# Expert results stored in place order and gathered at the end, in place of a scatter per tile (two-layer early-fusion block, one core)

## The chip, the cores and the metric

One core of a Trainium2 chip runs the whole block. The metric is the device time of one execution in microseconds (us). Engines are TensorE (PE; its weight loads are PEld), VectorE (DVE), ScalarE (ACT), GpSimd (POOL) and SyncE (SP); SPq and POOLq stand for the queues of transfers that SP and GpSimd issue.

## What is computed

An image is cut into patch tokens, a class token and 512 text tokens are joined to them (4 sequences of 549 tokens, 256 features), and two layers follow: gated linear attention and a routed mixture of experts, then linear attention and a flat mixture of experts. The change lies in the routed mixture:

```python
logits = x_flat @ gate_W
gates = jax.nn.softmax(logits, axis=-1)
tk_g, tk_i = jax.lax.top_k(gates, 2)
tk_g = tk_g / (jnp.sum(tk_g, axis=-1, keepdims=True) + 1e-08)
cw = jnp.sum(jax.nn.one_hot(tk_i, 8) * tk_g[..., None], axis=1)
out = x_flat
for e in range(8):
    h = jax.nn.relu(x_flat @ W1[e] + b1[e])          # 256 -> 512
    out = out + cw[:, e:e + 1] * (h @ W2[e] + b2[e])  # 512 -> 256
```

x_flat is the layer-normed residual, and out is added to the residual.

## The kernel before

Five stages follow each other with a barrier of all engines between them: tokens, gated linear attention, sparse experts, linear attention, flat experts. The change touches the third, `stage_sparse_experts`, and its helper `Route`. Sequences are padded to 550 tokens, so there are 2200 tokens in 18 tiles of 128 (the last has 24).

The stage normalizes the tokens and stores them to a DRAM tensor `x_dram` (lines 1505 to 1512), while weights are loaded and split into a high and a low part. `Route.choose` (lines 1300 to 1383) picks two experts for each token and gives each of the 4400 (token, choice) pairs a place: places are sorted by expert, and each expert's part is padded to whole tiles of 128. That makes at most SLOTS = 42 tiles of places. `pos` holds, for each token and choice, its place; an inversion on TensorE gives for each place its pair, from which `token` (the row of x_dram to fetch) and `dest` (the row of z_dram to write, 2 x token + choice, or a spare row for an empty place) are made; `expert` holds the expert of each tile.

Then the loop over the 42 tiles t runs on all engines, each with its own order written out by hand:

- GpSimd gathers the 128 rows of x for tile t with one indirect transfer (`gather`, line 1550; three buffers, so gather t + 3 waits for TensorE's transpose of tile t). In the same program order it scatters the results: `scatter(t)` (line 1555) waits for y of tile t and writes its 128 rows of 1 KB to their rows of `z_dram` by an indirect transfer. In iteration t it issues gather t + 3, then scatter t - 2.
- SP (lines 1524 to 1531) reads the expert number of tile t into a register, waits for the bias add of tile t - 2, loads the expert's first bias row, broadcast to 128 partitions (b1, 256 KB, two buffers), waits for y of tile t - 2 and loads the second bias row (b2, 128 KB, two buffers).
- TensorE turns x of a tile (line 1748), multiplies by W1 (lines 67 to 69 under `go_up`), turns the hidden rows (line 1765) and multiplies by W2 (`go_down`).
- ScalarE makes the high parts (lines 1605, 1611). VectorE adds b1 (line 1684), makes the low parts (lines 1688, 1676), and adds b2 to make y (`finish`, line 1697; three buffers y, so y of tile t waits until the scatter of tile t - 3 has landed). In iteration t it does add_bias(t), split_hidden(t - 1), split_x(t + 2), finish(t - 2).

After the loop SP waits for all scatters and loads, for each of the 18 tiles of tokens, the pairs of result rows (256 KB, plain; line 1538) into one of six buffers z. VectorE adds both rows, weighed, to the held residual (lines 1717 and 1720), TensorE turns the sum (line 1803) and ScalarE copies it to h (line 1623). With that the stage ends.

Of the kernel before, what the change touches and what calls it, by code (L numbers as in the profile page):

```python
# [6 lines left out]
F32 = mybir.dt.float32  # L7
# [8 lines left out]
P = 128  # L16
# [1180 lines left out]
class Route:  # L1197
# [7 lines left out]
    def __init__(self, nc, m, sb, sem, gate_w):  # L1205
# [27 lines left out]
        self.slot = sb("gate_slot", [P, SLOTS], BF16)  # L1233
        self.spare = sb("gate_spare", [P, SLOTS])
        self.which = sb("gate_which", [P, 2, TILES, 2], BF16)
        (self.high, self.val, self.empty, self.n_after) = (
            sb(f"gate_{n}", [P, SLOTS]) for n in ("high", "val", "empty", "n_after"))
        (self.dest, self.from1, self.token, self.expert) = (
            sb(f"gate_{n}", [P, SLOTS], I32) for n in ("dest", "from1", "token", "expert"))
        self.loaded = sem("gate_loaded")  # L1240
# [12 lines left out]
        self.expert_ready = sem("gate_expert_ready")  # L1253
        self.dest_ready = sem("gate_dest_ready")
        self.cw_ready = sem("gate_cw_ready")

    def constants(self, pool):
        nc = self.nc
        made = [0]

        def link(ins):
            made[0] += 1
            ins.then_inc(self.const_chain, 1)
            pool.wait_ge(self.const_chain, made[0])

        nc.gpsimd.memset(self.valid[:], 1.0)
        nc.gpsimd.memset(self.ones[:], 1.0)
        nc.gpsimd.memset(self.one8[:], 1.0)
        nc.gpsimd.memset(self.not_below[:], -1.0)
        nc.gpsimd.iota(self.rank[:], [[0, TILES], [-1, E]], base=E, channel_multiplier=0, allow_small_or_imprecise_dtypes=True)  # L1270
        nc.gpsimd.iota(self.lane[:], [[1, P]], base=0, channel_multiplier=0, allow_small_or_imprecise_dtypes=True)
        nc.gpsimd.iota(self.slot[:], [[1, SLOTS]], base=0, channel_multiplier=0, allow_small_or_imprecise_dtypes=True)
        nc.gpsimd.iota(self.spare[:], [[TT, SLOTS]], base=2 * NT + 1, channel_multiplier=1, allow_small_or_imprecise_dtypes=True)
        nc.gpsimd.iota(self.which[:, :, :, 0], [[0, 2], [1, TILES]], base=0, channel_multiplier=0, allow_small_or_imprecise_dtypes=True)
        nc.gpsimd.iota(self.which[:, :, :, 1], [[1, 2], [0, TILES]], base=1, channel_multiplier=2, allow_small_or_imprecise_dtypes=True)
        link(nc.gpsimd.memset(self.not_first[:], 1.0))
        link(nc.gpsimd.memset(self.valid[:, TILES - 1:TILES], 0.0))
        nc.gpsimd.affine_select(out=self.not_below[:], in_=self.not_below[:], compare_op=ALU.is_ge, fill=0.0, base=0,
                                pattern=[[-1, P]], channel_multiplier=1)
        nc.gpsimd.memset(self.not_first[:, :, 0:1], 0.0)  # L1280
        link(nc.gpsimd.memset(self.valid[0:REST, TILES - 1:TILES], 1.0))
        for k in range(2):
            last = nc.gpsimd.tensor_tensor(self.which[:, :, :, k], self.which[:, :, :, k], spread(self.valid[:], 1, 2), ALU.mult)
        last.then_inc(self.consts, 1)
# [15 lines left out]
    def choose(self, dve, logits, rstd, places, index, wanted, lanes, weighted):  # L1300
# [80 lines left out]
        nc.vector.tensor_scalar(self.token[:], self.from1[:], 1, None, ALU.logical_shift_right).then_inc(self.token_ready, 1)  # L1381
        link(nc.vector.scalar_tensor_tensor(self.empty[:], self.val[:], 0.0, self.spare[:], ALU.is_equal, ALU.mult))
        nc.vector.scalar_tensor_tensor(self.dest[:], self.val[:], -1.0, self.empty[:], ALU.add, ALU.add).then_inc(self.dest_ready, 1)

# [16 lines left out]
def stage_sparse_experts(nc, m, d):  # L1401
# [8 lines left out]
    with ExitStack() as ctx:  # L1410
# [38 lines left out]
        x_dram = nc.dram_tensor("moe_x_dram", (NT, D), F32, kind="Internal").ap()  # L1449
        z_dram = nc.dram_tensor("moe_z_dram", (2 * NT + SLOTS * TT, D), F32, kind="Internal").ap()  # L1450

# [25 lines left out]
        y_done = sem("y_done")  # L1477
        scattered = [sem(f"scattered{i}") for i in range(3)]
        b1_loaded = [sem(f"b1_loaded{i}") for i in range(2)]
# [7 lines left out]
        def rows(n):  # L1487
            return TT if n < TILES - 1 else REST
# [7 lines left out]
        with nc.Block() as block:  # L1496
            @block.sync
            def _(sp):
# [19 lines left out]
                for g in range(GROUPS):  # L1518
                    store_x(g)
                    if g + 3 < E:  # L1520
                        load_weights(g + 3)
                sp.wait_ge(route.expert_ready, 1)
                sp.wait_ge(route.index_full, 1)
                for t in range(SLOTS):
                    e = sp.value_load(route.expert[0:1, t:t + 1], min_val=0, max_val=E - 1)
                    if t >= 2:
                        sp.wait_ge(hid_done, t - 1)
                    sp.dma_start(b1[t % 2][:], d["L0_ffn_b1"][ds(e, 1)].rearrange("o n -> (o n)").partition_broadcast(P)).then_inc(b1_loaded[t % 2], 16)
                    if t >= 2:
                        sp.wait_ge(y_done, t - 1)  # L1530
                    sp.dma_start(b2[t % 2][:], d["L0_ffn_b2"][ds(e, 1)].rearrange("o n -> (o n)").partition_broadcast(P)).then_inc(b2_loaded[t % 2], 16)
                for i in range(3):
                    sp.wait_ge(scattered[i], 16 * len(range(i, SLOTS, 3)))
                pairs = z_dram[0:2 * NT].rearrange("(n c) d -> n (c d)", c=2)
                for n in range(TILES):
                    if n >= 6:
                        sp.wait_ge(second_added, n - 5)
                    sp.dma_start(z[n % 6][0:rows(n)], pairs[n * TT:n * TT + rows(n)]).then_inc(z_loaded[n % 6], 16)

            @block.gpsimd  # L1540
            def _(pool):
# [10 lines left out]

                def scatter(t):
                    pool.wait_ge(y_done, t + 1)
                    pool.indirect_dma_start(out=z_dram, out_offset=bass.IndirectOffsetOnAxis(ap=route.dest[:, t:t + 1], axis=0),  # L1555
                                            in_=y[t % 3][:], in_offset=None).then_inc(scattered[t % 3], 16)

# [3 lines left out]
                for t in range(NX):  # L1561
                    gather(t)
                pool.wait_ge(route.dest_ready, 1)
                for t in range(SLOTS + 2):
                    if t + NX < SLOTS:
                        gather(t + NX)
                    if t >= 2:
                        scatter(t - 2)

# [57 lines left out]
            def _(dve):  # L1627
# [64 lines left out]
                def finish(t):  # L1692
                    dve.wait_ge(down_full, t + 1)
                    dve.wait_ge(b2_loaded[t % 2], 16 * (t // 2 + 1))
                    if t >= 3:
                        dve.wait_ge(scattered[t % 3], 16 * (t // 3))
                    nc.vector.tensor_tensor(y[t % 3][:], down[t % 2][:, 0:D], b2[t % 2][:], ALU.add).then_inc(y_done, 1)  # L1697
# [14 lines left out]
                for n in range(TILES):  # L1712
                    r = rows(n)
                    dve.wait_ge(z_loaded[n % 6], 16 * (n // 6 + 1))
                    if n >= 3:
# [626 lines left out]
```

## Time and profile before

| | us |
|---|---|
| median of 3 runs (1127.92 to 1132.2) | 1128.01 |
| the profiled execution | 1131.81 |
| its span | 1130.1 |
| loop over tiles and tail of the expert stage, from the first gather to the last copy to h | 507.47 to 832.34 |

| engine | busy us | share |
|---|---|---|
| PE | 818.5 | 72% |
| PEld | 715.6 | 63% |
| DVE | 558.3 | 49% |
| POOL | 356.0 | 32% |
| ACT | 330.1 | 29% |

The span runs from the first to the last instruction of one execution. Starts are in us from the span's start. A group's row gives line, engine, operation, what is written and read, count, then busy us and the mean ns of one, then the idle time of the engine just before these instructions and what ended most of it; "issue" is idle time for which the profile shows no releaser. "DMA to landing" is the time from the start of a transfer's issue until its data has landed. PEclk is the granted clock of TensorE as a share of the full one.

### The profile page before, as it was taken

To read this page: it belongs to the slowest core of one execution; us is meant where nothing else is said; L and a number is where in the kernel's file an instruction comes from. 1 tells how busy PE (TensorE), PEld (TensorE's weight loads), DVE (VectorE), ACT (ScalarE), POOL (GpSimd) and SP (SyncE) were. 2 spreads that over 40 slices of the span, in tenths; PEclk is the share of its full clock that TensorE was granted. 3 is DMA by queue.
4 is the path that set the end of the run, shared out by engine and by line. 5 is a ranking of instruction groups with operands and counts; after the bars stand their busy time and mean duration, and the time that the engine had idled before them with its cause. 6 is when DMAs were issued, how large, how long until landed. Compare 5 with 4: busy or idle time off the path is not lost. (4 is left out here: it accounts for less than half of the span.)

```text
span 1130.1 us, 16168 instructions
## 1 busy us (share of the span) xinstructions
PE 818.5 (72%) x5325; PEld 715.6 (63%) x5325; DVE 558.3 (49%) x1132; ACT 330.1 (29%) x589; POOL 356.0 (32%) x268
## 2 busy tenths in 40 slices
PE   4576889889889896216666656666467998669991
PEld 3276879879889886205555545555326897359991
DVE  3835655655655645782222222222376546725540
ACT  2733333333333333601111111111057461700001
POOL 1512232232232224423222222222125000529990
PEclk9778999999999995557888898888667999889996
DMA  4111210210210106503333333333440000123412
GB/s 122 33 17 55 74 49 24 72 45 29 73 45 28 45 0 215 163 4 98 95 88 98 97 94 90 94 87 84 127 135 1 1 1 1 20 92 116 132 48 72
DMA packets 57668, 78.02 MB, mean 69 GB/s; under 512 B 12140, under 2 KB 39392, under 8 KB 56712
## 3 DMA queue, kind: packets, MB, share of 16 engines
q1 hardware_dynamic: 50908, 63.32, 19.8%
q0 software_dynamic: 4608, 13.11, 3.7%
q10 hardware_dynamic: 2100, 0.90, 0.4%
q8 instruction: 31, 0.51, 0.2%
q14 instruction: 21, 0.17, 0.1%
HBM read 67.17 MB, written 10.15 MB: 68 GB/s over the span
## 5 line engine op out<-in xcount | busy, mean ns | idle before, releaser
L1684 DVE TENSOR_TENSOR moe_hid<-moe_bank,moe_b 128x512 f32<-128x512 f32 x42 | 29.1, 692 | 204.9 <-issue 136.2
L67 PE MATMUL gla_pj<-gla_x_hi,gla_w_lo 128*128 128x274 f32 (+1 forms) x384 | 118.8, 309 | 6.6 <-DVE gla_query_t L855 4.0
L68 PE MATMUL gla_pj<-gla_x_lo,gla_w_hi 128*128 128x274 f32 (+1 forms) x384 | 114.7, 299 | 0.0
L69 PE MATMUL gla_pj<-gla_x_hi,gla_w_hi 128*128 128x274 f32 (+1 forms) x384 | 114.5, 298 | 0.0
L1555 POOL DMA_INDIRECT moe_z_dram<-moe_y,moe_gate_dest x42 | 41.4, 986 | 202.0 <-DVE moe_y L1697 202.0
L1765 PE MATMUL moe_bank<-ident,moe_hid 128*128 128x128 f32 x168 | 32.1, 322 | 92.5 <-DVE moe_hid L1684 92.5
L1611 ACT ACTIVATE moe_hid_hi<-moe_bank 128x512 fp32r<-128x512 f32 x42 | 25.1, 597 | 248.7 <-PE moe_bank L1765 248.7
L2177 POOL TENSOR_TENSOR h<-h,ffn_f_part 128x880 f32<-128x880 f32 x40 | 82.8, 2091 | 25.7 <-DVE ffn_f_part L2203 25.5
L1765 PEld LDWEIGHTS moe_bank<-ident,moe_hid 128*128 128x128 f32 x168 | 20.8, 159 | 109.9 <-DVE moe_hid L1684 109.4
L729 POOL TENSOR_TENSOR gla_query_dec<-gla_query_t,gla_since 128x1100 f32<-128x1100 f32 x16 | 40.6, 2543 | 152.9 <-DVE gla_query_t L855 121.2
L67 PEld LDWEIGHTS gla_pj<-gla_x_hi,gla_w_lo 128*128 128x128 f32 x384 | 76.5, 199 | 8.7 <-DVE gla_query_t L855 4.3
L2203 DVE SCALAR_TENSOR_TENSOR ffn_f_part<-ffn_f_ob,ffn_f_bias,ffn_cw_or_y 128x440 f32<-128x440 f32 x80 | 50.3, 672 | 56.7 <-PE ffn_f_ob L69 46.2
L68 PEld LDWEIGHTS gla_pj<-gla_x_lo,gla_w_hi 128*128 128x128 f32 x384 | 76.4, 199 | 0.0
L69 PEld LDWEIGHTS gla_pj<-gla_x_hi,gla_w_hi 128*128 128x128 f32 x384 | 75.9, 198 | 0.0
L67 PE MATMUL ffn_f_ob<-ffn_x_hi,ffn_f_lo 128*128 128x440 f32 x160 | 59.4, 371 | 9.0 <-DVE ffn_f_part L2203 9.0
L67 PE MATMUL moe_bank<-moe_w_hi,moe_hid_lo 128*128 x168 | 60.7, 361 | 4.5 <-issue 2.1
L69 PE MATMUL ffn_f_ob<-ffn_x_hi,ffn_f_hi 128*128 128x440 f32 x160 | 59.2, 370 | 0.0
L68 PE MATMUL ffn_f_ob<-ffn_x_lo,ffn_f_hi 128*128 128x440 f32 x160 | 59.0, 369 | 0.0
L68 PE MATMUL moe_bank<-moe_w_lo,moe_hid_hi 128*128 x168 | 55.8, 332 | 0.0
L69 PE MATMUL moe_bank<-moe_w_hi,moe_hid_hi 128*128 x168 | 55.7, 331 | 0.0
L1550 POOL DMA_INDIRECT moe_xg<-moe_x_dram,moe_gate_token x42 | 40.8, 971 | 39.3 <-DVE moe_gate_token L1381 20.6
L67 PEld LDWEIGHTS moe_bank<-moe_w_hi,moe_hid_lo 128*128 128x128 f32 x168 | 40.9, 243 | 11.7 <-issue 11.7
(363 smaller groups left out, 2238.2 us busy)
## 6 DMA issues: line engine op xcount, KB each, us to landing
moe_b<-in_L_ffn_b SPq DMA_DIRECT2D x42, 256.0 KB, 3.8
gla_sums<-decay_rows_dram SPq DMA_DIRECT2D x16, 550.0 KB, 5.9
moe_w_raw<-in_L_ffn_W SPq DMA_DIRECT2D x16, 512.0 KB, 5.3
ffn_cw_or_y<-cw_dram SPq DMA_DIRECT2D x7, 1100.0 KB, 5.9
moe_b<-in_L_ffn_b SPq DMA_DIRECT2D x42, 128.0 KB, 2.9
moe_z<-moe_z_dram SPq DMA_DIRECT2D x17, 256.0 KB, 3.7
tok_txt<-in_txt POOLq DMA_DIRECT2D x4, 512.0 KB, 9.9
gla_w_raw<-in_L_attn_Wq SPq DMA_DIRECT2D x8, 256.0 KB, 2.7
```

What stands on the lines that cost most here:

```text
L67: nc.tensor.matmul(out, w_lo, x_hi, start=first, stop=False)
L68: nc.tensor.matmul(out, w_hi, x_lo, start=False, stop=False)
L69: return nc.tensor.matmul(out, w_hi, x_hi, start=False, stop=last)
L729: nc.gpsimd.tensor_tensor(query_dec[s], query_t[s][:], since[s].rearrange("q h c t -> q h (c t)"), ALU.mult).then_inc(query_dec_ready[s], 1)
L1550: pool.indirect_dma_start(out=xg[t % NX][:], out_offset=None, in_=x_dram, in_offset=bass.IndirectOffsetOnAxis(ap=route.token[:, t:t + 1], ...
L1555: pool.indirect_dma_start(out=z_dram, out_offset=bass.IndirectOffsetOnAxis(ap=route.dest[:, t:t + 1], axis=0), in_=y[t % 3][:], in_offset= ...
L1611: nc.scalar.activation(hid_hi[t % 2][:].rearrange("p k t -> p (k t)"), ht[t % 2][:], ACT.Relu).then_inc(hi_done, 1)
L1684: nc.vector.tensor_tensor(hid[t % 2][:], up[t % 2][:], b1[t % 2][:], ALU.add).then_inc(hid_done, 1)
L1765: last = nc.tensor.transpose(ht[t % 2][:, hc * TT:(hc + 1) * TT], hid[t % 2][:, hc * P:(hc + 1) * P], m.ident[:])
L2177: nc.gpsimd.tensor_tensor(m.h[:, :, at], m.h[:, :, at], part[k % 2][:], ALU.add).then_inc(summed, 1)
L2203: nc.vector.scalar_tensor_tensor(part[k % 2][:, kc], ob[k % DEPTH * KC + kc][:, 0:G], bias[:, ds(i * 2 + s, 1), kc], cw[s][:, g * G:(g + 1 ...
```

## The change

y of a tile is no longer scattered. SP stores it by a plain transfer to row t x 128 onward of a DRAM tensor `y_dram`, in the order of places (`store_y`), in the loop right after its wait for y and before the load of b2; the last two stores follow the loop. GpSimd's loop has only the gathers of x. At the end GpSimd waits for all stores and, for each of the 18 tiles of tokens, gathers the first and the second result row of each token by `pos` into the two halves of z (`collect`), 36 indirect transfers in place of SP's 18 plain loads. `dest`, `spare` and `empty` go, with an iota on GpSimd and two instructions on VectorE.

```diff
-        self.spare = sb("gate_spare", [P, SLOTS])
...
-        nc.gpsimd.iota(self.spare[:], [[TT, SLOTS]], base=2 * NT + 1, channel_multiplier=1, allow_small_or_imprecise_dtypes=True)
...
         nc.vector.tensor_scalar(self.token[:], self.from1[:], 1, None, ALU.logical_shift_right).then_inc(self.token_ready, 1)
-        link(nc.vector.scalar_tensor_tensor(self.empty[:], self.val[:], 0.0, self.spare[:], ALU.is_equal, ALU.mult))
-        nc.vector.scalar_tensor_tensor(self.dest[:], self.val[:], -1.0, self.empty[:], ALU.add, ALU.add).then_inc(self.dest_ready, 1)
...
-        z_dram = nc.dram_tensor("moe_z_dram", (2 * NT + SLOTS * TT, D), F32, kind="Internal").ap()
+        y_dram = nc.dram_tensor("moe_y_dram", (SLOTS * TT, D), F32, kind="Internal").ap()
...
+                def store_y(t):
+                    sp.dma_start(y_dram[t * TT:(t + 1) * TT], y[t % 3][:]).then_inc(y_stored[t % 3], 16)
...
                     if t >= 2:
                         sp.wait_ge(y_done, t - 1)
+                        store_y(t - 2)
                     sp.dma_start(b2[t % 2][:], d["L0_ffn_b2"][ds(e, 1)].rearrange("o n -> (o n)").partition_broadcast(P)).then_inc(b2_loaded[t % 2], 16)
-                for i in range(3):
-                    sp.wait_ge(scattered[i], 16 * len(range(i, SLOTS, 3)))
-                pairs = z_dram[0:2 * NT].rearrange("(n c) d -> n (c d)", c=2)
-                for n in range(TILES):
-                    if n >= 6:
-                        sp.wait_ge(second_added, n - 5)
-                    sp.dma_start(z[n % 6][0:rows(n)], pairs[n * TT:n * TT + rows(n)]).then_inc(z_loaded[n % 6], 16)
+                for t in (SLOTS - 2, SLOTS - 1):
+                    sp.wait_ge(y_done, t + 1)
+                    store_y(t)
...
-                def scatter(t):
-                    pool.wait_ge(y_done, t + 1)
-                    pool.indirect_dma_start(out=z_dram, out_offset=bass.IndirectOffsetOnAxis(ap=route.dest[:, t:t + 1], axis=0),
-                                            in_=y[t % 3][:], in_offset=None).then_inc(scattered[t % 3], 16)
+                def collect(n):
+                    if n >= 6:
+                        pool.wait_ge(second_added, n - 5)
+                    for c in range(2):
+                        at = c * TILES + n
+                        pool.indirect_dma_start(out=z[n % 6][0:rows(n), c * D:(c + 1) * D], out_offset=None, in_=y_dram,
+                                                in_offset=bass.IndirectOffsetOnAxis(ap=route.pos[0:rows(n), at:at + 1], axis=0)).then_inc(z_loaded[n % 6], 16)
...
-                pool.wait_ge(route.dest_ready, 1)
-                for t in range(SLOTS + 2):
-                    if t + NX < SLOTS:
-                        gather(t + NX)
-                    if t >= 2:
-                        scatter(t - 2)
+                for t in range(NX, SLOTS):
+                    gather(t)
+                for i in range(3):
+                    pool.wait_ge(y_stored[i], 16 * len(range(i, SLOTS, 3)))
+                for n in range(TILES):
+                    collect(n)
...
                     if t >= 3:
-                        dve.wait_ge(scattered[t % 3], 16 * (t // 3))
+                        dve.wait_ge(y_stored[t % 3], 16 * (t // 3))
...
-                    dve.wait_ge(z_loaded[n % 6], 16 * (n // 6 + 1))
+                    dve.wait_ge(z_loaded[n % 6], 32 * (n // 6 + 1))
```

## Rows read from the trace of the kernel before

**Rows 1.** Costliest groups: the bias add and the scatter.
```profile
L1684 DVE TENSOR_TENSOR moe_hid<-moe_bank,moe_b 128x512 f32<-128x512 f32 x42 | 29.1, 692 | 204.9 <-issue 136.2
...
L1555 POOL DMA_INDIRECT moe_z_dram<-moe_y,moe_gate_dest x42 | 41.4, 986 | 202.0 <-DVE moe_y L1697 202.0
```

**Rows 2.** Timeline, one turn of the loop: start, duration, engine, [idle before].
```profile
645.71 0.41 DVE L1697 TENSOR_TENSOR moe_y<-moe_bank,moe_b 128x256 f32<-128x256 f32 x1
...
646.29 0.33 SPq L1531 DMA_DIRECT2D moe_b<-in_L_ffn_b  x1
...
646.40 0.99 POOL L1555 DMA_INDIRECT moe_z_dram<-moe_y,moe_gate_dest  x1 [4.83 <-DVE moe_y L1697]
...
647.38 0.33 SPq L1528 DMA_DIRECT2D moe_b<-in_L_ffn_b  x1
...
647.69 0.97 POOL L1550 DMA_INDIRECT moe_xg<-moe_x_dram,moe_gate_token  x1 [0.30 <-issue]
...
651.15 0.69 DVE L1684 TENSOR_TENSOR moe_hid<-moe_bank,moe_b 128x512 f32<-128x512 f32 x1 [5.02 <-issue]
...
651.89 0.66 PE L1765 MATMUL moe_bank<-ident,moe_hid 128*128 128x128 f32 x4 [2.76 <-DVE moe_hid L1684]
...
652.68 0.41 DVE L1697 TENSOR_TENSOR moe_y<-moe_bank,moe_b 128x256 f32<-128x256 f32 x1
```

**Rows 3.** Timeline of VectorE, bias adds of tiles 3 and 41.
```profile
531.89 0.69 DVE L1684 TENSOR_TENSOR moe_hid<-moe_bank,moe_b 128x512 f32<-128x512 f32 x1 [5.42 <-DMA moe_b<-in_L_ffn_b]
...
802.17 0.69 DVE L1684 TENSOR_TENSOR moe_hid<-moe_bank,moe_b 128x512 f32<-128x512 f32 x1 [5.29 <-issue]
```

**Rows 4.** Timeline of the tail, from the last y to the last copy.
```profile
808.68 0.42 DVE L1697 TENSOR_TENSOR moe_y<-moe_bank,moe_b 128x256 f32<-128x256 f32 x1 [1.63 <-PE moe_bank L69]
809.39 0.97 POOL L1555 DMA_INDIRECT moe_z_dram<-moe_y,moe_gate_dest  x1 [1.09 <-DVE moe_y L1697]
...
814.53 0.48 DVE L1717 SCALAR_TENSOR_TENSOR moe_held<-moe_z,moe_gate_cw,moe_held 128x256 f32<-128x256 f32 x1 [5.42 <-DMA moe_z<-moe_z_dram]
...
830.66 0.47 DVE L1717 SCALAR_TENSOR_TENSOR moe_held<-moe_z,moe_gate_cw,moe_held 24x256 f32<-24x256 f32 x1
...
832.13 0.21 ACT L1623 ACTIVATE h<-moe_bank 128x48 f32<-128x48 f32 x1 [0.22 <-PE moe_bank L1803]
```

**Rows 5.** Timeline of SP, the first six loads of the pairs, merged.
```profile
811.87 2.71 SPq L1538 DMA_DIRECT2D moe_z<-moe_z_dram  x6
```

**Rows 6.** Timeline of SP, a store of x and the transfer after it.
```profile
439.28 0.37 SPq L1509 DMA_DIRECT2D moe_x_dram<-moe_xs  x1
439.69 0.49 SPq L1500 DMA_DIRECT2D moe_w_raw<-in_L_ffn_W  x1
```

**Rows 7.** Landing of b1 (line 1528): all 42, issued at 520.25, issued at 783.50.
```profile
DMA to landing us min/median/max: 3.3/3.8/5.8
...
DMA to landing us min/median/max: 3.3/3.3/3.3
...
DMA to landing us min/median/max: 4.0/4.0/4.0
```

**Rows 8.** DMA queues from 520 to 808 us: packets, MB, share of 16 engines.
```profile
q1 hardware_dynamic: 11520, 15.73, 21.1%
```

**Rows 9.** GpSimd's first three gathers of x, and landing of all 42 (line 1550).
```profile
507.47 1.07 POOL L1550 DMA_INDIRECT moe_xg<-moe_x_dram,moe_gate_token  x1 [20.63 <-DVE moe_gate_token L1381]
508.85 0.97 POOL L1550 DMA_INDIRECT moe_xg<-moe_x_dram,moe_gate_token  x1 [0.30 <-issue]
510.12 0.94 POOL L1550 DMA_INDIRECT moe_xg<-moe_x_dram,moe_gate_token  x1 [0.30 <-issue]
...
DMA to landing us min/median/max: 2.8/3.8/7.2
```

**Rows 10.** Busy time by stretch: length, PE, PEld, DVE, ACT, POOL busy (count), PEclk, DMA share, GB/s.
```profile
643.10:650.40 7.30, 3.95 (x24) 3.11 (x24) 1.95 (x4) 0.87 (x2) 1.96 (x2) 1.00 0.32 100
...
789.10:796.40 7.30, 5.85 (x24) 4.78 (x22) 1.53 (x4) 0.60 (x1) 0.98 (x1) 0.65 0.32 73
```

More of the change, by code:

```diff
@@ L1233, in __init__ @@
         self.slot = sb("gate_slot", [P, SLOTS], BF16)
-        self.spare = sb("gate_spare", [P, SLOTS])
         self.which = sb("gate_which", [P, 2, TILES, 2], BF16)
[L1236 to L1239, printed above, removed]
+        (self.high, self.val, self.n_after) = (sb(f"gate_{n}", [P, SLOTS]) for n in ("high", "val", "n_after"))
+        (self.from1, self.token, self.expert) = (sb(f"gate_{n}", [P, SLOTS], I32) for n in ("from1", "token", "expert"))
         self.loaded = sem("gate_loaded")
@@ L1253, in __init__ @@
         self.expert_ready = sem("gate_expert_ready")
-        self.dest_ready = sem("gate_dest_ready")
         self.cw_ready = sem("gate_cw_ready")
@@ L1477, in stage_sparse_experts @@
         y_done = sem("y_done")
-        scattered = [sem(f"scattered{i}") for i in range(3)]
+        y_stored = [sem(f"y_stored{i}") for i in range(3)]
         b1_loaded = [sem(f"b1_loaded{i}") for i in range(2)]
```

## Prediction

> **What bounds the kernel now.** I read the costliest groups first [rows 1]. The group to see is the bias add of the expert stage (line 1684): 29 us of work, 205 us of idle time in front of it, most of it with no releaser. The scatter (line 1555) has 202 us of idle time in front of it too, but the view of who waited names nobody behind it in the loop, so that idle time costs nothing.
>
> Then I followed one tile of the loop in order of time over SP, GpSimd and VectorE [rows 2]. VectorE's y of a tile ends at 645.71 + 0.41 = 646.12. SP, which waited for it, issues the second bias row (b2) at 646.29 and, after it has read the next expert number, the first bias rows (b1) of the next tile at 647.38. The bias add of that tile starts at 651.15, 3.77 us after b1's issue. From there to the next y takes 652.68 + 0.41 - 651.15 = 1.94. One turn is a closed ring: b1's issue to the add (3.77 here), 1.94 of VectorE, 0.17 to b2's issue, 1.09 to b1's. TensorE isn't in it: at 651.89 it had been idle 2.76 us. I timed the 39 turns by the first and last add that wait for b1 [rows 3]: (802.17 - 531.89) / 38 = 7.11 us a tile, so b1 takes on average 7.11 - 3.20 = 3.91 us from issue to add. **The loop is set by SP's queue and by how long b1 is under way**, and what is put into SP's queue between y and b1 lengthens every turn.
>
> The tail comes last [rows 4]: last y ends at 809.10, last scatter starts 809.39, the first load of the pairs is issued at 811.87 [rows 5], VectorE starts on it at 814.53 and on the last tile at 830.66, 0.95 a tile, the last copy ends at 832.13 + 0.21 = 832.34. So 23.2 us from the last y to the end of the stage, paced by VectorE.
>
> **The change part by part.**
>
> *The plain store, 42 of them on SP.* It stands between the wait for y and b2, so in the ring. The nearest row is a store of the same direction from the same queue: 0.37 us, with the next transfer issued 0.41 after it [rows 6]. Ends: 0.33, what b2's issue takes by itself, and 0.48, the distance of the unwaited loads of the pairs ((2.71 - 0.32) / 5, [rows 5]). I take 0.41, the same direction and queue. Stores of tiles 0 to 38 stand ahead of b1 of tiles 3 to 41, 39 times: 39 x 0.41 = **+16.0 us** (12.9 to 18.7). The other three stores follow the last b1 and are hidden there, but for the last, below.
>
> *The scatter gone, 42 on GpSimd.* GpSimd has spare time in every turn [rows 2], so the freed 0.99 a tile gives nothing by itself. The gathers of x, each now issued when its buffer frees instead of behind the scatter (some 1.8 us sooner), land long before TensorE wants them: nothing.
>
> *What b1 meets on the DMA engines.* The scatter's and the gather's packets no longer lie right around b1's, and the store's and the earlier gather's lie ahead of it. One b1, issued before the first scatter, landed in 3.3 us against a median of 3.8; one issued after the last gather of x, with scatters still going, took 4.0 [rows 7]. So the gather is not what slows it, the scatter may be. The ends are a gain of 0.5 a tile and a loss of the store's own transfer: 21.1% of 288 us for b1 and b2 of 40 tiles is 1.52 us for 384 KB [rows 8], so 0.51 for the store's 128 KB. I take 0, since the store writes the same bytes as the scatter did, and, issued 1.5 us before b1, is nearly through when b1 begins.
>
> The Trainium skill (DMA: Bandwidth & Descriptors, SWDGE vs HWDGE vs iDMA) puts plain transfers on SP or ScalarE and leaves irregular ones to GpSimd, with a first byte about 0.4 us sooner from the hardware path; by that rule alone 42 stores would bring an estimated 17 us. The rows above oppose it: nobody in the loop waits for a landed scatter, and only the last one is on the path.
>
> *Route.* An iota and two VectorE instructions go, the latter some 0.2 us each beside a VectorE that then waits 7 us for the first tile; the wait for dest goes from behind GpSimd's third gather. Nothing, since the first turn waits for x and b1.
>
> *The tail.* GpSimd has to issue 36 gathers, after all stores landed. From last y to the first gather I take what it is now to the first load of the pairs: 811.87 - 809.10 = 2.77 (a store of 2.4 us or so and the wake-up, as the last scatter). The pitch of unwaited indirect gathers is that of the first three of x [rows 9]: 0.97 of work and 0.30 between, 1.27; the first distance is 1.38. The last starts 35 x 1.27 = 44.5 later. It lands some 3 us on (gathers of x took 2.8 at the least, 3.8 in the median [rows 9]). From VectorE's last pair to the end is 832.34 - 830.66 = 1.68 [rows 4]. Sum: 2.8 + 44.5 + 3.0 + 0.1 + 1.7 = 52.1 against 23.2: **+28.9 us**. VectorE's 0.95 a tile, TensorE's and ScalarE's work now hide under 2.54 a tile. SP's 18 loads go, and had been hidden but for the first. Ends: a pitch of 0.97, if the 0.30 vanishes (-10.5), and 1.38 (+3.9) with a landing of 3.8 (+0.8).
>
> **Sum:** 16.0 + 28.9 = 44.9. The profiled execution took 1131.81 us, 1.7 more than its span of 1130.1, and 3.8 more than the median of 1128.01; I add the sum to the median, as nothing in it scales: 1128.0 + 44.9 = **1173 us**, 4% slower. Own range of this case: 1128 + 12.9 + 18.4 = 1159 to 1128 + 18.7 + 33.6 = 1180.
>
> **TensorE's clock.** With longer turns TensorE rests longer, and the granted clock, now 1.00 in some turns and 0.65 in the worst, may fall. The same 24 matmuls were busy 3.95 us at 1.00 and 5.85 at 0.65 [rows 10]; carried on to 0.5 that is some 6.7. With the 0.74 from add to TensorE's start it makes 7.4, still under the new turn of 7.11 + 0.41 = 7.52. So even the lower level, 1.2 GHz, throughout would hardly be seen. It gets no case of its own.
>
> **Rivals.**
> - *b1 lands sooner* (chance 0.22). If the scatter's packets are what keeps b1 from 3.3 us, each turn gains 0.5: 39 x 0.5 = 19.5, so 1153. For it: the one b1 before any scatter. Against: that one had no b2 right ahead, and it was of another expert.
> - *The store delays b1* (0.12). Store, b2 and b1 stand in one queue; if b1 has to wait for the full store, 0.51 a turn: +20, 1193. For it: a b1 can take as long as 5.8 [rows 7], so something does stand in its way at times. Against: now 1.09 us lie between b2 and b1, more than b2's share of the packets. The Trainium skill (the same page and section) says that the two paths feed different queues in each DMA engine and are served in turn; by that, the store moves from beside b1 into its own line, which is this rival.
> - *The quiet queues pay for everything* (0.03). b1 would find the DMA engines as the first load of the pairs does, 256 KB as well, whose user started 2.66 us after its issue [rows 4, 5]. From 3.91 to 2.66 is 1.25 a turn, 48.8 in all: 1173 - 49 = 1124, not slower. It decides from a b1 of 3.91 - 44.9 / 39 = 2.76 down. Against: no b1 landed under 3.3, the one after the last gather least of all.
> - *The change doesn't pace the tail by GpSimd*: if descriptors for one gather were made while the last one still issued, the pitch would be under 0.97. The three first gathers ran back to back without it; it is the low end of my tail, not a case.
>
> **How the numbers follow.** My forecast 0.60, the three rivals 0.22, 0.12 and 0.03, and 0.03 for a tail or a clock worse than I think, over 1195. A range of 1150 to 1194 takes in the forecast, the earlier b1 and the delaying store with most of their ends, and leaves out some 15 in 100. A measurement of this kernel can tell about 0.5%, 5.6 us, from no change. Slower 0.95; the same 0.03 (the quiet queues); faster 0.02 (those queues with a faster pitch besides).
>
> **What would show it.** In the changed profile: SP's store 0.41 before b2 in every turn; turns of 7.5 us in place of 7.1; b1 from issue to add still 3.9 (3.4 would be the first rival, 4.4 the second). GpSimd idle but for gathers in the loop, then 36 at 1.27 us, TensorE nearly idle meanwhile; some 52 us from the last y to the end of the stage. The stages before and after unchanged. It would be wrong if a tail gather cost under 0.9 or over 1.5 us, or if the loop got shorter.

## The result and the profile after

The changed kernel takes **1169.09 us** (median of 4, 1166.31 to 1172.9) against 1130.11 of the kernel before in the same four rounds: a ratio of 1.0346, 95% interval 1.0303 to 1.0389. It is slower by 39 us; 45 had been forecast.

In the costliest groups of the changed kernel the bias add (now line 1680) still heads the list, with 8 us more idle time in front of it than in [rows 1]. The scatter is gone, and the 36 gathers at the end (line 1551, 34.2 us of work) are new:

```profile
L1680 DVE TENSOR_TENSOR moe_hid<-moe_bank,moe_b 128x512 f32<-128x512 f32 x42 | 29.1, 692 | 213.1 <-issue 163.6
```

The timeline of the changed kernel (start, duration, engine, line, [idle before]) gives the add of tile 3, one turn from a y to the next add, the add of tile 41 and the tail:

```profile
535.35 0.69 DVE L1680 TENSOR_TENSOR moe_hid<-moe_bank,moe_b 128x512 f32<-128x512 f32 x1 [5.75 <-DMA moe_b<-in_L_ffn_b]
...
639.02 0.41 DVE L1693 TENSOR_TENSOR moe_y<-moe_bank,moe_b 128x256 f32<-128x256 f32 x1
...
639.46 0.33 SPq L1516 DMA_DIRECT2D moe_y_dram<-moe_y  x1
639.98 0.33 SPq L1528 DMA_DIRECT2D moe_b<-in_L_ffn_b  x1
640.05 0.94 POOL L1543 DMA_INDIRECT moe_xg<-moe_x_dram,moe_gate_token  x1 [6.71 <-PE moe_bank L1744]
641.12 0.33 SPq L1524 DMA_DIRECT2D moe_b<-in_L_ffn_b  x1
...
644.50 0.69 DVE L1680 TENSOR_TENSOR moe_hid<-moe_bank,moe_b 128x512 f32<-128x512 f32 x1 [5.07 <-issue]
...
813.32 0.69 DVE L1680 TENSOR_TENSOR moe_hid<-moe_bank,moe_b 128x512 f32<-128x512 f32 x1 [5.46 <-issue]
...
819.43 0.42 DVE L1693 TENSOR_TENSOR moe_y<-moe_bank,moe_b 128x256 f32<-128x256 f32 x1 [1.23 <-PE moe_bank L69]
822.34 0.94 POOL L1551 DMA_INDIRECT moe_z<-moe_y_dram,moe_gate_pos  x1 [49.70 <-DMA moe_y_dram<-moe_y]
...
866.29 0.89 POOL L1551 DMA_INDIRECT moe_z<-moe_y_dram,moe_gate_pos  x1 [0.30 <-issue]
...
868.70 0.47 DVE L1713 SCALAR_TENSOR_TENSOR moe_held<-moe_z,moe_gate_cw,moe_held 24x256 f32<-24x256 f32 x1 [1.11 <-DMA moe_z<-moe_y_dram,moe_gate_pos]
...
870.17 0.21 ACT L1619 ACTIVATE h<-moe_bank 128x48 f32<-128x48 f32 x1 [1.43 <-PE moe_bank L1799]
874.77 0.39 SPq L1872 DMA_DIRECT2D attn_raw<-in_L_attn_Wk  x1
```

Three things are to be seen. In the turn, y ends at 639.43, and the store, b2 and b1 leave SP at 639.46, 639.98 and 641.12; in [rows 2] b2 and b1 left 0.17 and 1.26 after y, here b1 leaves 1.69 after it. In the tail GpSimd issues 36 transfers without a pause, one every (866.29 - 822.34) / 35 = 1.26 us. And the last copy ends at 870.38, but the next stage's first transfer leaves only at 874.77.

Laid side by side, each number from the timelines (the turn and the two parts of the ring are means over the 38 turns between the adds of tiles 3 and 41):

| | before | after | difference over the stage |
|---|---|---|---|
| end of y to issue of b1 (part of the turn) | 1.28 | 1.71 | +16 |
| b1's issue to the add (part of the turn) | 3.89 | 3.66 | -9 |
| turn | 7.11 | 7.32 | +7.7 |
| last add to last y | 6.93 | 6.53 | -0.4 |
| last y to last copy | 23.24 | 50.53 | +27.3 |
| last copy to next stage | 1.2 | 4.4 | +3.2 |

The last four rows add up to 37.8 us. The spans differ by 41.1; the other 3.3 lie outside the loop and the tail, nearly all of them ahead of the first gather (507.47 against 510.96), where the change takes away one iota and two short VectorE instructions and adds nothing.

### The profile page after: what moved, and what is told of

Read it like the earlier page. It is cut to its first block and busy times, and to the rows that moved or that the text cites. A ratio compares the mean times of both kernels' runs of the same rounds, so it can differ in the third digit from the quotient of the medians.

```text
span 1171.2 us, 16182 instructions
## 1 busy us (share of the span) xinstructions
PE 826.8 (71%) x5325; PEld 724.3 (62%) x5325; DVE 559.8 (48%) x1130; ACT 330.1 (28%) x589; POOL 347.7 (30%) x261
## 5 line engine op out<-in xcount | busy, mean ns | idle before, releaser
L1551 POOL DMA_INDIRECT moe_z<-moe_y_dram,moe_gate_pos x36 | 34.2, 949 | 60.4 <-DMA moe_y_dram<-moe_y 49.7
```

The lines of the kernel that those rows point to most:

```text
L1551: pool.indirect_dma_start(out=z[n % 6][0:rows(n), c * D:(c + 1) * D], out_offset=None, in_=y_dram, in_offset=bass.IndirectOffsetOnAxis(ap= ...
```

## The experiments

Rounds on the chip give the ratio to the kernel before. The other columns come from each one's timeline, by the same rows as above; where I name a turn, it is the distance of the adds of tiles 3 and 41 by 38.

| kernel | ratio (95%) | turn | b1's issue to add, median / mean | last y to last copy |
|---|---|---|---|---|
| before | 1 | 7.11 | 3.83 / 3.89 | 23.2 |
| changed | 1.0346 (1.0303 to 1.0389) | 7.32 | 3.47 / 3.66 | 50.5 |
| plain_tail | 1.0058 (1.0032 to 1.0084) | 7.34 | 3.47 / 3.54 | 22.6 |
| store_behind_b1 | 1.0193 (1.0152 to 1.0233) | 6.98 | 3.59 / 3.76 | 50.4 |
| no_scatter | 0.9916 (0.9887 to 0.9945) | 6.96 | 3.49 / 3.73 | 23.2 |
| store_by_gpsimd | 1.0284 (1.0246 to 1.0323) | 7.23 | 3.94 / 4.00 | 50.8 |
| no_gather | 0.9938 (0.9913 to 0.9963) | 7.05 | 3.68 / 3.82 | 23.3 |
| wide_tail | 1.0138 (1.0105 to 1.0171) | 7.45 | 3.72 / 3.80 | 29.9 |
| before_b1_early | 0.9062 (0.9006 to 0.9118) | 4.46 | | 23.2 |
| after_b1_early | 0.9093 (0.9066 to 0.9120) | 3.85 | | 50.2 |
| b1_and_gather_early | 0.8773 (0.8740 to 0.8805) | 3.66 | | 23.3 |
| late_gather | 1.0101 (1.0061 to 1.0141) | 7.12 | 3.78 / 3.90 | 23.1 |

The changed kernel, plain_tail and wide_tail have the same loop, and their mean way of b1 is 3.66, 3.54 and 3.80: one profile tells it to about 0.13 us. What follows on b1's way leans on the ratios.

**The tail alone: plain_tail.** Loads of y_dram by SP in place of the gathers.

```diff
+                for i in range(3):
+                    sp.wait_ge(y_stored[i], 16 * len(range(i, SLOTS, 3)))
+                pairs = y_dram[0:2 * NT].rearrange("(n c) d -> n (c d)", c=2)
+                for n in range(TILES):
+                    if n >= 6:
+                        sp.wait_ge(second_added, n - 5)
+                    sp.dma_start(z[n % 6][0:rows(n)], pairs[n * TT:n * TT + rows(n)]).then_inc(z_loaded[n % 6], 16)
...
-                for i in range(3):
-                    pool.wait_ge(y_stored[i], 16 * len(range(i, SLOTS, 3)))
-                for n in range(TILES):
-                    collect(n)
...
-                    dve.wait_ge(z_loaded[n % 6], 32 * (n // 6 + 1))
+                    dve.wait_ge(z_loaded[n % 6], 16 * (n // 6 + 1))
```

> The changed kernel with its 36 gathers at the end replaced by 18 plain loads of y_dram by SP, as the kernel before had of z_dram (left out: the gathering by place; each token gets some other rows). If the tail costs what GpSimd's 36 issues at 1.25 us take, the stretch from the last y to the end of the stage goes back from 50.3 to about 23 us and the kernel lands some 27 us under the changed one, about 1.01 times the kernel before (the 8 to 12 us of the longer turns stay). If instead the gathers only show a cost that the longer loop hides, or the tail is held by the landing of the last store, less than 10 us comes back.

It came as the theory had it: the tail goes back to 22.6 us and the ratio to 1.0058. Of the 39 us, (1.0346 - 1.0058) x 1130 = 33 are the gathers at the end, more than the 27 of the tail; the 3.2 at the stage's end go as well (here the next stage starts 1.2 us after the last copy), and the rest is within the intervals. What is left, 0.58% or 6.6 us (interval 3.6 to 9.5), is the loop.

**Per transfer or per byte: wide_tail.** One indirect transfer of rows of 2 KB for each tile in place of two of 1 KB.

```diff
-                    for c in range(2):
-                        at = c * TILES + n
-                        pool.indirect_dma_start(out=z[n % 6][0:rows(n), c * D:(c + 1) * D], out_offset=None, in_=y_dram,
-                                                in_offset=bass.IndirectOffsetOnAxis(ap=route.pos[0:rows(n), at:at + 1], axis=0)).then_inc(z_loaded[n % 6], 16)
+                    pool.indirect_dma_start(out=z[n % 6][0:rows(n)], out_offset=None, in_=y_dram.rearrange("(n c) d -> n (c d)", c=2),
+                                            in_offset=bass.IndirectOffsetOnAxis(ap=route.token[0:rows(n), n:n + 1], axis=0)).then_inc(z_loaded[n % 6], 16)
...
-                    dve.wait_ge(z_loaded[n % 6], 32 * (n // 6 + 1))
+                    dve.wait_ge(z_loaded[n % 6], 16 * (n // 6 + 1))
```

> The changed kernel with 18 gathers of rows of 2 KB at the end in place of 36 of 1 KB: the same bytes, half the indirect transfers (left out: the right places, the rows are those that token names). If the tail is paced by GpSimd's 1.25 us per transfer, whatever its bytes, the first gather to the last is 17 x 1.25 = 21 us in place of 44, the tail about 28 us in place of 50.5, and the kernel some 22 us under the changed one, ratio 1.015. If it is paced by the rows or bytes gathered, the pitch rises towards 2.5 us and the tail stays near 50.

The tail is 29.9 us and the ratio 1.0138. GpSimd's timeline in this kernel, first and last transfer of the tail:

```profile
825.78 0.95 POOL L1549 DMA_INDIRECT moe_z<-moe_y_dram,moe_gate_token  x1 [52.33 <-DMA moe_y_dram<-moe_y]
...
848.42 0.90 POOL L1549 DMA_INDIRECT moe_z<-moe_y_dram,moe_gate_token  x1 [0.30 <-issue]
```

Eighteen start within 22.6 us, 1.33 apart in the mean, with twice the bytes in each. The tail's price is GpSimd's issue, per transfer; the bytes hardly count, nor do the rows: the last gather, of 24 rows, takes 0.89 us in the changed kernel and 0.90 here, where one of 128 rows takes 0.94 or 0.95.

**SP's queue: store_behind_b1.**

```diff
                     sp.dma_start(b1[t % 2][:], d["L0_ffn_b1"][ds(e, 1)].rearrange("o n -> (o n)").partition_broadcast(P)).then_inc(b1_loaded[t % 2], 16)
+                    if t >= 3:
+                        store_y(t - 3)
                     if t >= 2:
                         sp.wait_ge(y_done, t - 1)
-                        store_y(t - 2)
...
+                store_y(SLOTS - 3)
```

> The changed kernel with each store in SP's queue moved from between the wait for y and b2 to behind the next b1. By the theory that the ring y, b2, b1, add sets the turn, the 0.51 us that the store takes in SP's queue leaves the ring: turns of about 6.8 us in place of 7.32, 39 x 0.51 = 20 us less, a ratio of about 1.017 to the kernel before. If what the store gives or takes comes by the DMA engines and not by SP's queue, the turn stays near 7.3. If the store's packets beside b1's slow it, b1 from issue to add rises from 3.67 towards 3.9 and half of the gain is lost.

The ratio is 1.0193, 17 us under the changed kernel, by a move of 39 issues in one queue. Adds of tiles 3 and 41:

```profile
530.07 0.69 DVE L1682 TENSOR_TENSOR moe_hid<-moe_bank,moe_b 128x512 f32<-128x512 f32 x1 [4.99 <-DMA moe_b<-in_L_ffn_b]
...
795.40 0.69 DVE L1682 TENSOR_TENSOR moe_hid<-moe_bank,moe_b 128x512 f32<-128x512 f32 x1 [4.83 <-issue]
```

The turn is 6.98, 0.33 less, with 0.43 given back by the queue (y to b1 1.28 again) and 0.10 more on b1's way, inside what one profile tells. So the store's cost in the loop is its place in SP's queue. The ring of the prediction stands.

**What lengthened b1's way: no_scatter, no_gather, store_by_gpsimd.** The first two are the kernel before with one kind of GpSimd's transfers left out; the third moves the plain stores to GpSimd, where the scatters stood.

In no_scatter:

```diff
                 for i in range(3):
-                    sp.wait_ge(scattered[i], 16 * len(range(i, SLOTS, 3)))
-                pairs = z_dram[0:2 * NT].rearrange("(n c) d -> n (c d)", c=2)
+                    sp.wait_ge(scattered[i], 16)
+                pairs = x_dram.rearrange("(n c) d -> n (c d)", c=2)
...
                     pool.wait_ge(y_done, t + 1)
-                    pool.indirect_dma_start(out=z_dram, out_offset=bass.IndirectOffsetOnAxis(ap=route.dest[:, t:t + 1], axis=0),
-                                            in_=y[t % 3][:], in_offset=None).then_inc(scattered[t % 3], 16)
+                    if t >= SLOTS - 3:
+                        pool.indirect_dma_start(out=z_dram, out_offset=bass.IndirectOffsetOnAxis(ap=route.dest[:, t:t + 1], axis=0),
+                                                in_=y[t % 3][:], in_offset=None).then_inc(scattered[t % 3], 16)
...
-                    if t >= 3:
-                        dve.wait_ge(scattered[t % 3], 16 * (t // 3))
```

In no_gather:

```diff
                 for t in range(SLOTS + 2):
-                    if t + NX < SLOTS:
-                        gather(t + NX)
...
-                    pe.wait_ge(gathered[t % NX], 16 * (t // NX + 1))
+                    pe.wait_ge(gathered[t % NX], 16)
```

In store_by_gpsimd, from the changed kernel:

```diff
                         sp.wait_ge(y_done, t - 1)
-                        store_y(t - 2)
...
-                for t in range(NX, SLOTS):
-                    gather(t)
+                def store_y(t):
+                    pool.wait_ge(y_done, t + 1)
+                    pool.dma_start(y_dram[t * TT:(t + 1) * TT], y[t % 3][:]).then_inc(y_stored[t % 3], 16)
+
+                for t in range(SLOTS + 2):
+                    if t + NX < SLOTS:
+                        gather(t + NX)
+                    if t >= 2:
+                        store_y(t - 2)
```

> The kernel before with 39 of 42 scatters left out (the last three stand, the pairs at the end are loaded from another tensor, so most expert results are left out); GpSimd's waits and the times of its gathers of x stay. Theory: the scatter's packets lie around b1's and lengthen its way; then b1 from issue to add falls from 3.91 to about 3.6, the turn from 7.11 to 6.8, and the kernel from 1130 to about 1118 us, ratio 0.99. Rival: it was the gather of x, issued 1.8 us later than in the changed kernel, that slowed b1; then nothing moves here, turn 7.1, ratio 1.00.

> The kernel before with the gathers of x of tiles 3 to 41 left out (their tiles compute with the rows of the first three), the scatters as they were. In the kernel before a gather starts 0.3 us behind b1's issue, in the changed one before it, and in the kernels with a transfer of GpSimd at the place of the scatter it starts late too. If the late gather is what lengthens b1's way, b1 from issue to add falls from 3.89 to about 3.6 in the mean (median 3.5) and the turn to 6.8 us. If it is the scatter, b1 stays at a median of 3.8 and the turn at 7.1.

> The changed kernel with the plain stores issued by GpSimd where the scatters were, instead of by SP. SP's queue is then as in the kernel before. If the scatter's cost to b1 was in its rows' places in DRAM or its indirect form, b1 lands as fast as in the changed kernel and the turn is about 6.8 us. If it was that any transfer of GpSimd's queue runs beside b1 just then, b1 from issue to add stays at 3.9 and the turn at 7.1. The tail of 50 us stays; total about 1.015 to 1.025 times the kernel before.

Without the scatters the kernel is 0.84% faster, 9.5 us or 0.24 a turn; without the gathers 0.62%, 7.0 us or 0.18 a turn. Their profiles show less, turns shorter by 0.16 and by 0.07. Neither theory alone is right: each of GpSimd's transfers, issued as they are within 1 us of b1, costs it some, and the changed kernel drops one and moves the other ahead. How its 0.23 a turn divides between the two isn't shown; the two ratios together would make 0.42. The plain store from GpSimd brings back the long way (mean 4.00), though it is neither a scatter nor indirect. It leaves SP's queue as before, worth 16 us, and yet the kernel is only 0.6%, 7 us, better than with the store from SP, with intervals that overlap. b1's way, 4.00 in place of 3.66, takes 13 of the 16 back, and 2.5 of the 7 aren't the loop's: the next stage starts 1.9 us after the last copy in place of 4.4. Of the two turns that I had named, 7.1 came (7.23) and not 6.8, and the ratio lies just above the expected 1.025.

The Trainium skill (DMA: Bandwidth & Descriptors, Issuing engines are not separate DMA queues) says that transfers of all issuing engines interleave on the same 16 DMA engines and that spreading them only saves the sequencer's time. By that, the move to GpSimd would be worth SP's 16 us and no more or less; the turns of the two profiles, 7.32 and 7.23, show 3.4 over 38 turns. That the transfers share the engines agrees with b1's longer way.

**Opening the ring: before_b1_early and after_b1_early.** SP issues b1 of tile t + 2 behind b2 of tile t; with the store in the second.

```diff
-                for t in range(SLOTS):
-                    e = sp.value_load(route.expert[0:1, t:t + 1], min_val=0, max_val=E - 1)
-                    if t >= 2:
-                        sp.wait_ge(hid_done, t - 1)
-                    sp.dma_start(b1[t % 2][:], d["L0_ffn_b1"][ds(e, 1)].rearrange("o n -> (o n)").partition_broadcast(P)).then_inc(b1_loaded[t % 2], 16)
+                def load_b1(t):
+                    e = sp.value_load(route.expert[0:1, t:t + 1], min_val=0, max_val=E - 1)
+                    if t >= 2:
+                        sp.wait_ge(hid_done, t - 1)
+                    sp.dma_start(b1[t % 2][:], d["L0_ffn_b1"][ds(e, 1)].rearrange("o n -> (o n)").partition_broadcast(P)).then_inc(b1_loaded[t % 2], 16)
+                    return e
...
+                chosen_by = [load_b1(0), load_b1(1)]
+                for t in range(SLOTS):
                     if t >= 2:
                         sp.wait_ge(y_done, t - 1)
-                    sp.dma_start(b2[t % 2][:], d["L0_ffn_b2"][ds(e, 1)].rearrange("o n -> (o n)").partition_broadcast(P)).then_inc(b2_loaded[t % 2], 16)
+                    sp.dma_start(b2[t % 2][:], d["L0_ffn_b2"][ds(chosen_by[t], 1)].rearrange("o n -> (o n)").partition_broadcast(P)).then_inc(b2_loaded[t % 2], 16)
+                    if t + 2 < SLOTS:
+                        chosen_by.append(load_b1(t + 2))
```

> The kernel before with SP issuing b1 of tile t + 2 behind b2 of tile t, when the add of tile t has freed its buffer, instead of b1 of tile t + 1: every b1 is issued a full turn sooner. By my theory the ring y, b2, b1, add sets the turn of 7.11 us; opened so, it allows two turns for 7.1 us, and TensorE becomes the bound, whose 24 matmuls take about 4.0 us at the full granted clock: turns of 4.1 to 4.6 us, the kernel 95 to 115 us shorter, ratio about 0.91. If b1 was only the last of several things that end together, the turn stays over 6 us.

> The changed kernel with the same edit of SP's order. The store's 0.51 us in SP's queue is then not on the path: turns as in the run with the scatter and b1 early, 4.1 to 4.6 us, and the whole difference between the two is the tail, 50.5 - 23.2 = 27 us. Ratio about 0.935. If the store still lengthens the turn when b1 has a turn of slack, the difference is 27 + 8 or more.

The first came at the expected ratio, 0.9062, with turns of 4.46, but not with TensorE as the bound: it was busy 104 of the 120 us from 530 to 650. The second did not come as expected: it was to be 27 us slower than the first, and it is 5 (1031.33 against 1026.04), because its turn is 3.85. Who waited for whom in the same stretch, total, times, longest; first the kernel with the scatter, then the changed one, both with b1 early:

```profile
PEld moe_bank L1754 <- DMA moe_xg<-moe_x_dram,moe_gate_token: 9.2, 12, 2.2
...
PE moe_bank L1754 <- DMA moe_xg<-moe_x_dram,moe_gate_token: 6.3, 8, 1.9
```

```profile
POOL moe_xg L1549 <- PE moe_bank L1750: 90.9, 32, 3.6
```

With the scatter TensorE waits for gathered x, 9.2 us in its weight loads and 6.3 more in its matmuls; in the changed kernel GpSimd waits for TensorE, so its gathers are always in time. In the long ring of the original loop that had been worth nothing. Here it is worth (4.46 - 3.85) x 38 = 23 us, and pays for most of the tail.

**b1_and_gather_early** asks whether that gain needs the change at all. The scatter kernel with b1 early, and the gather one tile further ahead in GpSimd's order (SP's edit is that of before_b1_early):

```diff
                 for t in range(SLOTS + 2):
-                    if t + NX < SLOTS:
-                        gather(t + NX)
+                    if t == 0:
+                        gather(NX)
+                    if t + NX + 1 < SLOTS:
+                        gather(t + NX + 1)
                     if t >= 2:
                         scatter(t - 2)
```

> The kernel before with b1 a turn early and, on GpSimd, each gather of x one turn further ahead of the scatter in program order (gather t + 4 ahead of scatter t - 2; the same three buffers). With b1 early alone the scatter kernel's turn was 4.46 us and the changed kernel's 3.85; TensorE waited for gathered x in 26 tiles only with the scatters. If that is because the gather stands behind the wait for y and the scatter in GpSimd's queue, the turn now falls to about 3.9 and the kernel to about 1004 us, ratio 0.887, below all others. If it is the scatter's traffic, the turn stays at 4.4.

994.42 us, ratio 0.8773: 138 us below the kernel before and **the fastest of all**. Busy times from 530 to 650 us (PE, PEld, DVE, ACT, POOL, then PEclk, DMA share, GB/s):

```profile
530.00:650.00 120.00, 119.24 (x812) 105.92 (x810) 65.70 (x135) 28.82 (x67) 65.13 (x67) 1.00 0.69 184
```

TensorE is busy 119.24 of 120 us at a granted clock of 1.00, 2.4 GHz. The scatter's traffic was no bound; its place in GpSimd's queue, ahead of the gather, was.

The ring through b1 is still there, now closed over two turns. From the timeline, a y, the b1 that SP issues behind it, and the add that uses that b1:

```profile
609.06 0.41 DVE L1705 TENSOR_TENSOR moe_y<-moe_bank,moe_b 128x256 f32<-128x256 f32 x1
...
610.73 0.33 SPq L1528 DMA_DIRECT2D moe_b<-in_L_ffn_b  x1
...
614.47 0.69 DVE L1692 TENSOR_TENSOR moe_hid<-moe_bank,moe_b 128x512 f32<-128x512 f32 x1 [0.84 <-issue]
```

In the mean over the tiles it takes 1.29 us from the end of y to b1's issue, 4.06 to the add and 1.94 to the end of the y that follows: 7.29, two turns of 3.65. In after_b1_early it is 1.76 + 3.94 + 1.93 = 7.63, two turns of 3.82. In both kernels every add from tile 2 on starts 0.08 us after its b1 has landed; in before_b1_early only 19 of these 40 do. So TensorE, busy as it is, isn't shown to be the bound, and the store in SP's queue still costs after_b1_early about 0.2 us a turn, half of its price in the changed kernel. Whether a third buffer of b1 would gain more is untried.

**The stage's end: late_gather.** The kernel before with one gather more, at the very end.

```diff
+                pool.wait_ge(second_added, TILES)
+                pool.indirect_dma_start(out=xg[0][:], out_offset=None, in_=x_dram,
+                                        in_offset=bass.IndirectOffsetOnAxis(ap=route.token[:, 0:1], axis=0)).then_inc(gathered[0], 16)
+                pool.wait_ge(gathered[0], 16 * (len(range(0, SLOTS, NX)) + 1))
```

> The kernel before with one more gather of x by GpSimd at the very end of the stage, behind the wait for the last weighed sum. In the changed kernel the next stage begins 4.4 us after the last copy of this one, in the kernel before 1.2, and GpSimd is unseen for 7.6 us behind its last gather there. If GpSimd needs those 7.6 us after any late indirect transfer before it passes the barrier, the next stage starts about 8 us after the last copy, 7 us later than before. If only the landing (about 2.7 us) holds it, the next stage starts 2 to 3 us later than before.

The ratio is 1.0101 (11 us), and the next stage starts 10.7 us after the last copy, later than either theory had it. The view of the line that closes the stage's block (minimum, median and maximum in ns, then the start) shows what GpSimd does, here, in the changed kernel, in the kernel before and in no_scatter, in this order:

```profile
L1496 POOLq DRAIN  x1: 7000/7000/7000, 844.5 to 844.5; - x1
```

```profile
L1489 POOLq DRAIN  x1: 18499/18499/18499, 855.1 to 855.1; - x1
```

```profile
L1496 POOLq DRAIN  x1: 8141/8141/8141, 809.2 to 809.2; - x1
```

```profile
L1496 POOLq DRAIN  x1: 4959/4959/4959, 807.6 to 807.6; - x1
```

It is a DRAIN of GpSimd's queue. In late_gather it starts at 844.5, 0.2 us after the awaited landing, and takes 7.0, so landing and DRAIN add up. In the changed kernel it ends at 855.1 + 18.5 = 873.6, 6.4 after the end of the last gather's issue at 867.18, and in the kernel before at 817.3, 6.9 after the last scatter's 810.36. There it was over 15 us before the last copy; behind the gathers at the end it is the last thing. No DMA queue moves anything from the last landing to the end of the DRAIN, some 5 us in the changed kernel and 7.2 in late_gather.

The time isn't a constant. Counted from the end of the last issue, over all kernels, it goes with the number of indirect transfers that GpSimd has issued in the stage:

| indirect transfers in the stage | kernels | us from the last issue to the DRAIN's end |
|---|---|---|
| 45 | no_scatter, no_gather | 3.8 |
| 60 | wide_tail | 5.0 |
| 78 | changed, store_behind_b1, after_b1_early | 6.4 |
| 84 | before, before_b1_early, b1_and_gather_early | 6.9 |

That is some 0.08 us for each. late_gather, with 85, fits with its 7.0 from the DRAIN's start. Two kernels stand apart: plain_tail with 42 has 4.7, its last transfer having landed 3.0 us after the end of its issue (1.4 to 1.8 in the others), and store_by_gpsimd, with 78 and 42 plain stores between them, has 3.8, which the count doesn't explain. What GpSimd does in the DRAIN stays open.

## Why the prediction came out near

- **What bounds the kernel:** right. The ring through SP's queue and b1 is shown by store_behind_b1 and, most plainly, by before_b1_early.
- **The store in SP's queue, +16.0:** the term was 39 x 0.41. From y to b1 it measured 0.43 more a turn, 16 in 38 turns. But from the store to b2 it is 0.52, not 0.41; the store leaves 0.03 after y, where b2 had left 0.17 after it, and b1 follows b2 0.05 later than before (1.16 for 1.11). That the sum fits is luck.
- **b1's way, taken at 0:** mis-sized. The first reason given for 0, that the store writes the same bytes as the scatter did, doesn't hold: it became 0.23 shorter a turn, about half of the first rival's 0.5, and by plain_tail the loop costs 6.6 us, not 16. So the first rival, at 0.22, was half true. I excluded the gather of x by the one b1 issued after the last of them; no_gather shows it counts. The second rival, a store that delays b1, is out: b1's way got no longer with the store ahead of it, and store_behind_b1 doesn't shorten it. The third would have needed a way of 2.76.
- **The tail, +28.9:** +27.3. The pitch of 1.27 was 1.26, the wait for the last store 2.5 in place of 2.8, since a store lands in 1.7, and the last gather was used after 2.4 in place of 3.1.
- **The stage's end:** missed. I costed GpSimd's work behind the tail at nothing, and it was +3.2: the DRAIN, whose cover of 15 us goes when GpSimd works to the end. Its length was in the trace of before.
- **Gathers of x in time, and the scatter gone from GpSimd: nothing.** Right for this loop, and only for it. The store does land sooner from SP (1.7 us) than from GpSimd (3.1 in store_by_gpsimd), but nobody in the loop waits for it.
- **TensorE's clock:** it didn't bind, as said. Its granted clock from 522 to 813 us was 0.85. The four turns of the changed kernel at 0.52 to 0.54 kept TensorE busy 6.1 to 6.3 us and took 6.8 to 7.1, no more than others; 6.7 had been estimated for 0.5. In the tail it was at 0.50, 1.2 GHz, which costs nothing there.

So 45 was forecast and 39 measured: 8.7 too much in the loop, nearly all of it b1's way, and 1.6 in the tail, 3.2 too little for the end; the rest is within the measurement. That the miss is only 6 us is in part luck, as the term left out at the end hides a third of what was too much in the loop.

## What to carry to other kernels

Look for the ring first: a queue that holds a prefetch behind the wait for a result turns two buffers into one, and one issue put into it, or taken out, costs or gains its full time every turn (half of it once the ring closes over two turns). Moving work out of a loop pays only if the loop waited for it; here nobody waited for the scatter, which cost the loop some 0.2 us a turn through b1's way (no_scatter), and its replacement was paid at 1.26 us per indirect transfer with nothing beside it. Where an engine works to the very end of a stage, look also for what it still has to do there, as GpSimd's DRAIN. And the order of issues inside two queues gave 138 us here, where the change of the data's path had cost 39.

## What the runs showed of the hardware

- An indirect transfer of 128 rows of 1 KB costs GpSimd 0.95 us and 0.30 until the next (changed kernel, tail). One of 2 KB rows costs 1.33 in all (wide_tail), one of 24 rows 0.89 and the same 0.30.
- GpSimd's DRAIN at the end of this stage lasts on beyond its last issue, by 3.8 us after 45 indirect transfers to 6.9 after 84, and in the changed kernel and late_gather no DMA queue moves anything at its end; plain stores between them broke the row (3.8 after 78).
- A plain store of 128 KB to DRAM from SP lands in 1.7 us (median of 42), less than the 2.4 of the last scatter; the same store from GpSimd lands in 3.1 (store_by_gpsimd, median of 42).
- Two transfers of GpSimd's queue, issued within 1 us of a broadcast load of 256 KB, each lengthen its way, by 0.24 and 0.18 us a turn by the ratios of no_scatter and no_gather (0.16 and 0.07 by the turns of their profiles), though the DMA engines are a third busy [rows 10].
